# Attention pooling with layer norm: looped programs, row loads, and sums of a pair in one column group

### What is the reference?

```python
# padded_embeddings: (512, 200, 128) f32, lengths: (512,)
scores = jnp.einsum('bld,d->bl', padded_embeddings, w_att) + b_att[0]
mask = jnp.arange(L)[None, :] < lengths[:, None]
scores = jnp.where(mask, scores, -jnp.inf)
attn = jax.nn.softmax(scores, axis=-1)
pooled = jnp.einsum('bld,bl->bd', padded_embeddings, attn)
mu = jnp.mean(pooled, axis=-1, keepdims=True)
var = jnp.var(pooled, axis=-1, keepdims=True)
return (pooled - mu) * jax.lax.rsqrt(var + LN_EPS) * ln_gamma + ln_beta
```

### Which lines change?

Four things are changed together. The 50 matmuls of a pair all write the pair's own 32 partitions of `raw_ps` and accumulate there; `partial_ps`, `partial`, the copies on ScalarE, `fold` and its matmuls are gone. The middle tiles of each engine's program are in a loop. `w_att`, `ln_gamma`, `ln_beta` and `b_att` are loaded as single rows and spread over the partitions by a matmul with ones. The penalties of masked places, and gamma for the earlier rounds, lie in PSUM. Reading `raw_ps` moves by some rows within the VectorE program.

```diff
+    HEAD = 6
+    def each_tile(eng, step):
+        for t in range(HEAD):
+            step(0, t)
+        with eng.Fori(0, LAST_ROUND) as g:
+            for i in range(HEAD, HEAD + SLOTS):
+                step(g, i)
+        for i in range(HEAD, SLOTS):
+            step(LAST_ROUND, i)
...
-            act.dma_start(w_rep[:, :], row_vector(w_att).broadcast_to([P, D])).then_inc(w_landed, 16)
+            act.dma_start(rows_in[:, 0:D], row_vector(w_att)).then_inc(w_landed, 16)
...
-            def copy_partial(pair):
-                act.wait_ge(tiles_summed, 2 * pair + 2)
-                act.copy(partial[:, pair % 2, :], partial_ps[pair % 2][:, 0:D]).then_inc(partial_copied, 1)
...
+            pe.matmul(z_ps[:, 0:D], ones[:, :], rows_in[:, 0:D], start=True, stop=True)
+            pe.matmul(w_ps, ones[:, :], rows_in[:, 0:D], start=True, stop=True).then_inc(w_ps_ready, 1)
...
-            def weighted_sums(t):
-                half, b, pair = t % 2, t % BUFS, t // 2
-                if half == 0 and pair >= 2:
-                    pe.wait_ge(partial_copied, pair - 1)
-                pe.wait_ge(weights_ready, t + 1)
+            def weighted_sums(g, i):
+                half, b, q = i % 2, i % BUFS, i // 2 % GROUPS
+                if half == 0 and q == 0 and since(g, i, SLOTS):
+                    pe.wait_ge(raw_copied, g + i // SLOTS)
+                pe.wait_ge(weights_ready, tile(g, i) + 1)
                 for j in range(ROWS):
...
                     m = half * ROWS + j
-                    q = m % GROUPS
-                    done = pe.matmul(partial_ps[pair % 2][PB * q:PB * (q + 1), 0:D], weights[:, b, j, :],
-                                     xs[t % SLOTS][:, j, :],
-                                     start=(m < GROUPS), stop=(m >= 2 * ROWS - GROUPS))
+                    done = pe.matmul(raw_ps[PB * q:PB * (q + 1), 0:D], weights[:, b, j, :],
+                                     xs[i % SLOTS][:, j, :],
+                                     start=(m == 0), stop=(m == 2 * ROWS - 1))
                 done.then_inc(tiles_summed, 1)
...
-            def fold_groups(pair):
-                q = pair % GROUPS
-                if q == 0 and pair:
-                    pe.wait_ge(raw_copied, pair // GROUPS)
-                pe.wait_ge(partial_copied, pair + 1)
-                pe.matmul(raw_ps[PB * q:PB * (q + 1), 0:D], fold[:, :], partial[:, pair % 2, :],
-                          start=True, stop=True).then_inc(raw_summed, 1)
```

More of the change, by code:

```diff
@@ L35, in attention_pool_layernorm, with tile, pair_of, since @@
     LAST_LOADS = ((0, 8), (8, 17), (17, 22), (22, ROWS))
-    POOL_PARTS = (((3, 8), (8, 12)), ((3, 8), (8, 12)))
-    LAST_PARTS = ((3, 8), (8, 12))
+    POOL_PARTS = ((3, 8), (8, 12))
     POOL_FIRST, POOL_ROWS = 3, 9
     DVE_SPREAD = 9
[L41 to L52, removed]
+    HEAD = 6
+    def tile(g, i):
+        return SLOTS * g + i
+    def pair_of(g, i):
+        return GROUPS * g + i // 2
+    def since(g, i, n):
+        return not isinstance(g, int) or tile(g, i) >= n
+    def is_first(g, i):
+        return isinstance(g, int) and tile(g, i) == 0
+    def is_last(g, i):
+        return isinstance(g, int) and tile(g, i) == LAST
+    def loads_of(g, i):
+        return FIRST_LOADS if is_first(g, i) else LAST_LOADS if is_last(g, i) else LOADS
+    def load_with(g, i, j):
+        return [k for k, (lo, hi) in enumerate(loads_of(g, i)) if lo <= j < hi][0]
+    DVE_ROWS = [j for j in range(ROWS) if not POOL_PARTS[0][0] <= j < POOL_PARTS[-1][1]]
+    def each_tile(eng, step):
[6 more added lines that the diff above has]
+            step(LAST_ROUND, i)
     assert L % SEGS == 0 and D == P and PB == 32 and TILES % SLOTS == 0 and SLOTS % BUFS == 0
@@ L70, in attention_pool_layernorm @@
         xs = [sb(f"x_slot{s}", [P, ROWS, D]) for s in range(SLOTS)]
+        ones = sb("ones", [1, P])
+        rows_in = sb("rows_in", [1, 3 * D + 1])
         w_rep = sb("w_rep", [P, D])
-        gamma_rep = sb("gamma_rep", [P, D])
-        beta_rep = sb("beta_rep", [P, D])
-        b_rep = sb("b_rep", [P, 1])
+        rest_rep = sb("rest_rep", [P, 2 * D + 1])
+        gamma_rep, beta_rep, b_rep = rest_rep[:, 0:D], rest_rep[:, D:2 * D], rest_rep[:, 2 * D:2 * D + 1]
         ident = sb("ident", [P, P])
         sel = sb("sel", [P, 3 * TB])
-        fold = sb("fold", [P, PB])
         len_i = sb("len_i", [TILES, TB], I32)
@@ L107, in attention_pool_layernorm @@
         result = sb("result", [P, ROUNDS, D])
-        w_ps = psum("w_ps", [P, 512])
-        len_ps = psum("len_ps", [P, 512])
-        partial_ps = [psum(f"partial_ps{k}", [P, 512]) for k in range(2)]
+        vec_ps = psum("vec_ps", [P, 512])
+        w_ps, gamma_ps = vec_ps[:, 0:D], vec_ps[:, D:2 * D]
+        penalty = psum("penalty", [P, 2 * 512])[:, :].rearrange("p (t j) -> p t j", t=TILES)[:, :, 0:ROWS]
         raw_ps = psum("raw_ps", [P, 512])
         z_ps = psum("z_ps", [P, 512])
+        len_ps = raw_ps[:, 0:TILES]
         w_landed = sem("w_landed")
         len_landed = sem("len_landed")
-        b_landed = sem("b_landed")
-        gamma_landed = sem("gamma_landed")
-        beta_landed = sem("beta_landed")
+        rest_landed = sem("rest_landed")
+        ones_made = sem("ones_made")
         select_step = sem("select_step")
@@ L126, in attention_pool_layernorm @@
         w_ps_ready = sem("w_ps_ready")
-        x_landed = [[sem(f"x_landed{s}_{k}") for k in range(max(len(loads_of(t)) for t in range(s, TILES, SLOTS)))]
-                    for s in range(SLOTS)]
+        w_rep_ready = sem("w_rep_ready")
+        rest_ps_ready = sem("rest_ps_ready")
+        rest_rep_ready = sem("rest_rep_ready")
+        x_landed = [sem(f"x_landed{s}") for s in range(SLOTS)]
+        x_first_landed = [sem(f"x_first_landed{k}") for k in range(1, len(FIRST_LOADS))]
+        x_end_landed = [sem(f"x_end_landed{k}") for k in range(1, len(LAST_LOADS))]
         dve_scores = sem("dve_scores")
@@ L159, in row_vector, with wait_landed, of_round @@
             return v.rearrange("(o d) -> o d", o=1)
[L161 to L169, removed]
+        def wait_landed(eng, g, i, k):
+            if k == 0:
+                eng.wait_ge(x_landed[i % SLOTS], 16 * (g + i // SLOTS + 1))
+            else:
+                eng.wait_ge((x_first_landed if is_first(g, i) else x_end_landed)[k - 1], 16)
+        def of_round(buf, g):
+            return buf[:, bass.ds(g, 1), :].rearrange("p o d -> p (o d)")
         block = ctx.enter_context(nc.Block())
@@ L174, in _, with load @@
         def _(sp):
[L175 to L179, removed]
-                    sp.dma_start(xs[s][:, lo:hi, :].rearrange("p j d -> p (j d)"),
-                                 x_tiles[t, :, lo * D:hi * D]).then_inc(landed(t, k), 16)
+            def load(g, i):
+                s = i % SLOTS
+                for k, (lo, hi) in enumerate(loads_of(g, i)):
+                    landed = x_landed[s] if k == 0 else (x_first_landed if is_first(g, i) else x_end_landed)[k - 1]
+                    sp.dma_start(xs[s][:, lo:hi, :].rearrange("p j d -> p (j d)"),
+                                 x_tiles[tile(g, i), :, lo * D:hi * D]).then_inc(landed, 16)
+            for i in range(SLOTS):
+                load(0, i)
+            with sp.Fori(1, LAST_ROUND) as g:
+                for i in range(SLOTS):
+                    sp.wait_ge(tiles_summed, tile(g, i) - SLOTS + 1)
+                    load(g, i)
+            for i in range(SLOTS):
+                sp.wait_ge(tiles_summed, tile(LAST_ROUND, i) - SLOTS + 1)
+                load(LAST_ROUND, i)
             sp.wait_ge(result_ready, LAST_ROUND)
@@ L214, in _, with multiply, spread @@
             pool.wait_ge(zeros_written, 1 + BUFS)
[L215 to L225, removed]
+            pool.wait_ge(w_rep_ready, 1)
+            def multiply(g, i):
+                if since(g, i, 2):
+                    pool.wait_ge(act_scores, tile(g, i) - 1)
+                waited = -1
+                for lo, hi in POOL_PARTS:
+                    k = load_with(g, i, hi - 1)
+                    if k > waited:
+                        wait_landed(pool, g, i, k)
+                        waited = k
+                    pool.tensor_tensor(pool_prods[:, i % 2, lo - POOL_FIRST:hi - POOL_FIRST, :],
+                                       xs[i % SLOTS][:, lo:hi, :],
                                        w_rep[:, :].unsqueeze(1).to_broadcast([P, hi - lo, D]),
                                        ALU.mult).then_inc(prods_ready, 1)
[L229 to L233, removed]
+            def spread(g, i, lo=0, hi=ROWS):
+                b, half = i % BUFS, i % 2
+                pool.wait_ge(probs_ready, tile(g, i) + 1)
+                if since(g, i, BUFS):
+                    pool.wait_ge(tiles_summed, tile(g, i) - BUFS + 1)
                 pool.tensor_tensor(
@@ L238, in spread, with step @@
                     ALU.mult).then_inc(weights_ready, 1)
[L240 to L245, removed]
```

(219 more changed lines are left out.)

42 lines of the change are left out of this document (12 added, 30 removed).

### What did one profiled run look like?

The page is one execution under the profiler, slowest core; times in us unless marked ns, Lnnn a source line. Parts: engine busy times, 40 slices in busy tenths (PEclk is TensorE's granted clock), DMA queues, the critical chain, the costliest instruction groups (busy, mean ns, idle before and its releaser), DMA issues.

```text
span 150.3 us, 5558 instructions
## 1 busy us (share of the span) xinstructions
PE 69.1 (46%) x1698; PEld 60.1 (40%) x1698; DVE 133.1 (89%) x1141; ACT 104.2 (69%) x667; POOL 118.6 (79%) x112
## 2 busy tenths in 40 slices
PE   0001006645376925385844456352529244674580
PEld 0001005544355824264743455442427234663560
DVE  0085999999999999999999999999998998999843
ACT  3060747777879787777777777778787776777870
POOL 7163668979797979797989989797979797897610
PEclk9999999999955799969599977999995999789999
DMA  4899999999999999999999999999999999400002
GB/s 95 271 441 422 424 416 425 426 423 425 433 413 426 421 418 426 420 425 429 419 421 423 419 436 409 435 420 423 412 429 423 426 412 394 182 25 9 2 4 70
DMA packets 6525, 53.24 MB, mean 354 GB/s; under 512 B 864, under 2 KB 1888, under 8 KB 2656
## 3 DMA queue, kind: packets, MB, share of 16 engines
q1 hardware_dynamic: 5872, 52.69, 84.4%
q10 hardware_dynamic: 624, 0.20, 0.7%
HBM read 52.63 MB, written 0.26 MB: 352 GB/s over the span
## 4 chain that ended last, share of the span: by engine, by line
DMA 34%; POOL 32%; issue 12%; DVE 8%; PE 6%; ACT 4%; SPq 2%; POOLq 1%; ACTq 0%; DVEq 0%
DMA x_slot<-r_padded_embeddings_dram 34%; POOL pool_prods L224 25%; POOL weights L234 7%; PE partial_ps L334 5%; DVE dve_prods L400 5%; ACT pool_prods L259 4%; SPq L180 2%; DVE masked L410 1%; POOLq L60 0%; ACT probs L268 0%; DVE stats L441 0%; PE raw_ps L354 0%; DVE scores L400 0%; DVE result L459 0%; DVE scaled L449 0%
## 5 line engine op out<-in xcount | busy, mean ns | idle before, releaser
L400 DVE CUSTOM_DVE_ANT_0 dve_prods<-x_slot,w_ps 128x128 f32<-128x128 f32 x512 | 112.0, 275 | 8.4 <-ACT w_ps L253 4.7
L259 ACT ACTIVATE pool_prods<-pool_prods 128x128 f32<-128x128 f32 x288 | 84.8, 296 | 33.8 <-POOL pool_prods L224 20.3
L224 POOL TENSOR_TENSOR pool_prods<-x_slot,w_rep 128x640 f32<-128x640 f32 x64 | 89.9, 1425 | 9.5 <-DMA x_slot<-r_padded_embeddings_dram 6.0
L334 PE MATMUL partial_ps<-x_slot,weights 128*32 128x128 f32 x1600 | 65.8, 310 | 65.3 <-POOL weights L234 65.3
L334 PEld LDWEIGHTS partial_ps<-x_slot,weights 128*32 128x32 f32 x1600 | 55.5, 124 | 73.6 <-issue 36.9
L259 ACT ACTIVATION_READ_ACCUMULATOR pool_prods<-pool_prods 128x1 f32 x288 | 53.8, 187 | 0.0
L400 DVE DVE_READ_ACCUMULATOR2_ANT scores<- 128x1 f32 x512 | 40.0, 78 | 0.0
L234 POOL TENSOR_TENSOR weights<-probs,sel 128x400 f32<-128x400 f32 (+1 forms) x32 | 27.5, 860 | 15.5 <-ACT probs L268 14.6
L410 DVE TENSOR_TENSOR masked<-scores,penalty 128x50 f32<-128x50 f32 (+1 forms) x17 | 10.5, 615 | 1.8 <-ACT pool_prods L259 1.7
L268 ACT ACTIVATE probs<-masked,neg_max 128x25 f32<-128x25 f32 x32 | 9.6, 302 | 1.7 <-DVE neg_max L433 1.7
L354 PE MATMUL raw_ps<-partial,fold 128*32 128x128 f32 x32 | 7.8, 333 | 0.4 <-ACT partial L273 0.4
(11 more groups left out here) (37 smaller groups left out, 23.6 us busy)
## 6 DMA issues: line engine op xcount, KB each, us to landing
x_slot<-r_padded_embeddings_dram SPq DMA_DIRECT2D x30, 1600.0 KB, 17.5
x_slot<-r_padded_embeddings_dram SPq DMA_DIRECT2D x3, 512.0 KB, 7.9
x_slot<-r_padded_embeddings_dram SPq DMA_DIRECT2D x2, 576.0 KB, 11.9
x_slot<-r_padded_embeddings_dram SPq DMA_DIRECT2D x1, 320.0 KB, 17.2
x_slot<-r_padded_embeddings_dram SPq DMA_DIRECT2D x1, 192.0 KB, 17.4
out_dram<-result SPq DMA_DIRECT2D x1, 192.0 KB, 2.1
w_rep<-in_L_rec_w_att_dram ACTq DMA_DIRECT2D x1, 64.0 KB, 6.1
gamma_rep<-in_L_rec_ln_gamma_dram ACTq DMA_DIRECT2D x1, 64.0 KB, 8.8
```

The source lines that it names most:

```text
L224: pool.tensor_tensor(pool_prods[:, t % 2, lo - POOL_FIRST:hi - POOL_FIRST, :], xs[t % SLOTS][:, lo:hi, :], w_rep[:, :].unsqueeze(1).to_bro ...
L259: done = act.activation(prods, prods, ACT.Copy, accum_out=scores[:, t % BUFS, j:j + 1])
L334: done = pe.matmul(partial_ps[pair % 2][PB * q:PB * (q + 1), 0:D], weights[:, b, j, :], xs[t % SLOTS][:, j, :], start=(m < GROUPS), stop=( ...
L400: done = dve.tensor_tensor_reduce(dve_prods[:, t % 2, i, :], xs[t % SLOTS][:, j, :], w_ps[:, 0:D], 1.0, 0.0, ALU.mult, ALU.add, scores[:, ...
```

### How fast was the old version?

| what | before |
|---|---|
| device time, median of 3 runs (lowest to highest) | 152.37 us (151.89 to 153.25) |
| device time of the profiled execution | 151.99 us |
| span of the profiled execution | 150.3 us |
| busy share of VectorE, GpSimd, ScalarE, TensorE (matmul) | 89%, 79%, 69%, 46% |
| read from HBM | 52.63 MB |
| rate of the loads, windows from 20 to 120 us | 422 to 424 GB/s |
| mean granted clock of TensorE | 0.908 of full speed |
| chain of work that ended last | DMA 34%, GpSimd 32%, issue 12%, VectorE 8%, TensorE 6%, ScalarE 4% |

### Faster or slower?

Run time went up by 35.4%.

The changed kernel takes 206.4 us (median of 4 runs, 205.55 to 206.96) where the kernel before takes 152.13 us (median of 4 runs): the ratio is 1.354, with a 95% interval of 1.346 to 1.363. The span of the profiled execution grew from 150.3 to 205.2 us.

What follows compares the result with a forecast made beforehand. TensorE was taken to bound the kernel, its matmuls queuing in one block: 23.9 us to first weights, 176 us for 1600 records, 3.5 us of end and 1.7 us over the span gave 205 us; predicted 206 us, between 197 and 230.

Steps and rivals of the forecast that it cites:

- four blocks work side by side: TensorE before the change: records start 0.027 us apart because four blocks of 32 columns run at once, 0.11 us in one.
- a bad case: TensorE's queue in one block: at 0.14 us for a record in place of 0.11 us, the time would be 253 us.
- TensorE becomes the limit: Main loop: 50 queued records take 5.5 us for a tile, over the load's 3.9 us, so loads slow to TensorE's pace.
- The sum: Whole kernel: first weights at 23.9 us, 176 us of records, 3.5 us at the end, 1.7 us over the span: 205 us.
- the shorter setup: Start of the kernel: claimed, with the loops, to change little; first weights kept at 23.9 us.
- a TensorE which hardly pauses keeps the full clock: TensorE's matmuls: with hardly a pause it should keep the full clock, so 0.11 us for a record.
- stretches at the lower clock: TensorE's matmuls: stretches where a record lasts 0.42 us would add to the time; no total given.
- The way in which the prediction might have failed: TensorE: a tile stays under 2 us, giving 150 us; chance of faster by over 1% 0.03, within 1% 0.03.

### Why was the prediction right?

The prediction was 206 us, between 197 and 230, and the kernel took 206.4 us. The main cause of the measured outcome is the queue in one block of 32 output columns, which is also one set of 32 output partitions. A pair's 50 matmuls (100 records) now all write one set of 32 output partitions, a record starts every 0.109 us in place of every 0.027 us, a tile takes over 5.4 us of TensorE in place of 1.6 us, and the loads, which need 3.9 us for a tile, no longer set the pace. With the matmuls dealt again to four blocks, and the loops, row loads and penalties in PSUM kept, the kernel took 147.46 us (the four sums not added up); with the summing in one place alone put into the kernel before, 209.24 us.

Point by point:

- The prediction read from two distances between starts that four blocks work side by side: 0.027 us in a tile dealt to four blocks, and 0.14 us in the last fold, the small matmul whose two records use one block. It put 0.11 us, four times 0.027, into its sum and 0.14 us into a bad case. The reading held: the distance is 0.109 us. The 0.14 us came from an exceptional row, the only fold that starts after a pause of TensorE; of the other 15 folds in that trace eight have their two records 0.109 or 0.110 us apart, and seven, at the lower clock with records of 0.42 us, 0.213 or 0.214 us. With four PSUM banks used in turn within one block the kernel took 206.48 us, so the block counts and not the place in PSUM. With half of the columns streamed through the block, the distance fell to 0.056 us, so the streamed columns count and not the weight load, which the prediction had noted to last as long.
- That TensorE becomes the limit and the loads slow to it came true: it is 87% of the chain of work that ended last, and the loads went from some 420 to some 300 GB/s.
- The sum was 23.9 us until the first weights, 176 us for 1600 records, 3.5 us from the last matmul to the end and 1.7 us that the device time has over the span: 205 us. In the trace the first weights were ready at 20.9 us, 3 us sooner than the sum took over from the kernel before: the prediction said that the shorter setup changes little, and it is small beside 54 us, but it was not in the sum. The matmuls ran from 20.95 to 201.72 us, 180.8 us and not 176: 16 pairs of 10.95 us are 175.2 us, the first pair took 3.1 us more than the others, and the three changes of round, where TensorE waits for the copy of `raw_ps`, added 0.8 us each. From there to the end it was 3.5 us. So two terms missed by 3 and 5 us in opposite directions, and the closeness of the total owes something to that.
- That a TensorE which hardly pauses keeps the full clock held from 27 us on: every window of 20 us from 40 to 200 us reads a granted clock of 1.00, where the kernel before averaged 0.908. There the engine, with bursts of 1.6 us and pauses, fell to 0.50 in stretches. Before 27 us, after a rest of 10.4 us, the first 29 or so records ran at half the pace, which is the 3.1 us of the first pair; the prediction named stretches at the lower clock but put nothing for them into its sum.
- The way in which the prediction might have failed, records in one block overlapping as freely as in four and 150 us, did not occur. The time it named is about what four blocks give with the rest of the change (147.46 us, without the fold).

### What carries over to other kernels?

Matmuls with 32 output columns, as here, should go in turn to different sets of 32 output partitions where TensorE would otherwise be the limit: successive ones then run side by side, and a copy and a fold for each pair, which stood for 0.8 us at the end of the kernel before, are cheap beside a factor of four. TensorE at 46% busy was not half idle capacity to be spent; its busy time counted four streams at once, so ask from the distances between starts what the work would take in a single file: 1600 records 0.109 us apart are 174 us, more than the whole kernel took before. Before a change to an engine that looks free, compare that time for a tile with what the present limit needs for a tile, here 5.4 against 3.9 us.

### What did the runs show of the hardware?

The first matmuls of the changed kernel ran at about half the pace, while the granted clock read 1.00. These are windows of the trace after (start and end, us, then busy time and records of PE, PEld, DVE, ACT and POOL, the granted clock, the share of DMA, GB/s):

```profile
20.95:27.00 6.05, 6.05 (x29) 5.03 (x30) 6.05 (x58) 4.16 (x29) 6.05 (x5) 1.00 0.99 418
27.00:34.90 7.90, 7.90 (x77) 7.90 (x77) 7.00 (x68) 6.06 (x42) 7.09 (x7) 1.00 1.02 428
```

About 29 records in 6.05 us are 0.21 us each, twice 0.109, and the next stretch is at the usual pace (four of its 77 records are the short sums of the exponentials). TensorE had been idle for 10.4 us before. The granted clock doesn't show the lower level here, since the trace has no record of it before 27.0 us and a window without one reads 1.00; the mean of 0.998 leaves that stretch out too. The durations show it: the longest records are 421 ns beside a median of 273. In the kernel before both can be read together. In this window the granted clock is 0.50, that is 1.2 GHz of 2.4, and the matmul records that start in it last 417 to 419 ns:

```profile
43.50:44.50 1.00, 0.95 (x20) 0.88 (x24) 0.77 (x9) 0.77 (x6) 1.00 (x1) 0.50 1.01 413
```

The cost is the 3.1 us that the first pair took more, paid once; TensorE's later pauses are under 0.6 us.

The Trainium skill (TensorE: Matmul & The Clock Gate, Part 3: Packing small matmuls) says that matmuls with few output columns run concurrently when their outputs lie on distinct sets of 32 PSUM partitions, and gives a gain of 2.38 for three of them. The traces here agree for four of them: the distance between starts in four blocks is a quarter of that in one, 0.027 against 0.109 us. The same section says that a weight load overlaps with running matmuls only when the row group differs, though its text above names the background weight buffer as a second case. The run with half of the columns shows that the row group alone doesn't decide for these shapes: all matmuls of a pair use all rows and one block, the loads last 110 ns by their records, and a record starts every 56 ns.
